# Cross-attention with adapters: early work put into the order list, one joint output adapter product, and twelve narrow products among the query pieces

## The diff under test

The loads on SyncE get an order list of their own, LOADS; the query pieces, the splits of x and the query weights, the folds and the adapter parts go into ORDER; and WINDOWS is written anew throughout, so that the order of nearly all steps shifts. Of each stack of queries and keys one of three copies is issued by ScalarE (steps q_st2, k_st2) and two by SyncE. The second sum of probabilities on GpSimd is dropped: in all four units (before, in units 0 and 3) the denominators take the third part of the probabilities straight from probs, by four further products. The adapter product of the output runs once for both batches (224 columns) instead of once per batch (112 columns), and the closing products of batch 0 move behind it. The normalisation and the splits of its result go in two halves per unit. The row of ones in k_stack is written by a DMA instead of by GpSimd. Three groups of four products of 32 x 224 (step warm), whose result is not read, stand among the query pieces.

```diff
+LOADS = {
+    "wq": (-9.88, 16.39),
+    "kvab": (9.04, 10.91),
+    "qab": (13.24, 18.82),
+    "wkv": (15.90, 30.32),
+    "ctx0": (21.12, 32.71),
+    "ctx1": (33.39, 50.65),
 }
...
-DIRECT = (0, 3)
...
+WARM = (3, 4)
...
+NORM = RH // 2
...
-FOLD_BANKS = (5, 7, 5, 7, 5, 7, 5, 7)
+FOLD_BANKS = (5, 7, 6, 5, 7, 5, 7, 5)
...
-    "fold": [(-1.35, 6.50)],
+    "q": [(-7.25, 24.07)],
+    "fold": [(17.91, 24.34)],
+    "warm": [(-6.23, 22.16)],
...
             def stack_keys(b, j):
                 c0, c1 = K_COLS[b]
                 sp.wait_ge(k_lo_set, HALVES * (b + 1))
-                for n, src in enumerate((ks_hi, ks_hi, ks_lo)):
+                for n, src in enumerate((ks_hi, ks_hi)):
...
+            def stack_keys(b, j):
+                c0, c1 = K_COLS[b]
+                act.wait_ge(k_lo_set, HALVES * (b + 1))
+                act.dma_start(kst[2 * HD:3 * HD, j:NKV:JH, c0:c1].bitcast(F32),
+                              ks_lo[j * HD:(j + 1) * HD, :, c0:c1].bitcast(F32)).then_inc(k_in[b][j], 16)
...
+            def keep_warm():
+
+                for _ in range(WARM[1]):
+                    pe.matmul(ps[0:HD, XA_BANK, 0:ROWS], x_hi[:, 0, 0:HD], x_hi[:, 0, :], start=True, stop=True)
...
+                for j in range(JH):
+                    pe.matmul(ps[j * HD:(j + 1) * HD, DEN_BANK, 0:QH], ones[:, 0:HD],
+                              probs[:, (TC * u + TC - 1) % SLOTS, j, :], start=True, stop=False)
+                pe.wait_ge(sum_half, JH * (u + 1))
+                for j in range(JH):
+                    mm = pe.matmul(ps[j * HD:(j + 1) * HD, DEN_BANK, 0:QH], ones[:, 0:HD], prob_sum[:, j, :], start=False,
+                                   stop=True)
                 mm.then_inc(den_done, 1)
...
+                dst = ps[0:LST, T_BANK, 0:ROWS]
                 for kk in range(KC):
-                    pe.matmul(dst, a_st[:, kk, :], at_hi[:, kk, b, :], start=(kk == 0), stop=False)
-                    mm = pe.matmul(dst, a_even[:, kk, :], at_lo[:, kk, b, :], start=False, stop=(kk == KC - 1))
+                    pe.matmul(dst, a_st[:, kk, :], at_hi[:, kk, :, :], start=(kk == 0), stop=False)
+                    mm = pe.matmul(dst, a_even[:, kk, :], at_lo[:, kk, :, :], start=False, stop=(kk == KC - 1))
...
             for kind, u, i in ORDER:
-                if kind == "xa":
+                if kind == "q":
+                    q_piece(i)
+                elif kind == "warm":
+                    keep_warm()
+                elif kind == "xa":
                     x_a()
```

More of the change, by code:

```diff
@@ L45 @@
 LST = 6 * R
+ONES = NKV * TOK // TR // 3
 QW = HALVES * KC
@@ new lines @@
+    "wq_hi": [(-8.25, 7.82)],
+    "wq_lo": [(-10.37, 10.03)],
+    "x_lo": [(3.19, 20.74)],
+    "q": [(-7.25, 24.07)],
+    "kvab_hi": [(4.33, 4.35)],
+    "kvab_lo": [(3.32, 6.15)],
+    "qab_hi": [(-4.53, 25.61)],
+    "qab_a": [(8.89, 21.52)],
+    "qab_b": [(-5.73, 48.36)],
+    "fold": [(17.91, 24.34)],
+    "xa": [(21.86, 22.66)],
+    "xa_hi": [(15.56, 18.60)],
+    "xa_lo": [(24.69, 24.74)],
+    "xab": [(20.29, 26.13)],
+    "q_hi": [(21.40, 23.20)],
+    "q_lo": [(38.25, 42.70)],
+    "kv_add": [(18.27, 27.78)],
@@ new lines @@
+    "kv_hi": [(12.19, 30.56)],
+    "kv_lo": [(22.92, 30.00)],
+    "q_st2": [(30.85, 53.12)],
+    "k_st2": [(42.03, 51.91), (55.10, 60.70)],
+    "q_st": [(17.32, 48.93)],
+    "res_in": [(52.32, 67.31)],
+    "o_ab_in": [(49.19, 51.41)],
+    "o_ab_hi": [(51.12, 52.91)],
+    "o_ab_lo": [(48.05, 55.81)],
+    "warm": [(-6.23, 22.16)],
+    "c_hi": [(10.34, 31.01), (34.16, 41.73)],
+    "c_lo": [(44.91, 51.76), (33.71, 59.01)],
+    "k": [(26.41, 29.54), (37.72, 49.20)],
+    "k_out": [(39.91, 46.25), (49.33, 54.44)],
@@ new lines @@
+    "k_st": [(27.40, 50.57), (54.42, 58.73)],
+    "v": [(44.53, 45.41), (49.34, 54.89), (54.57, 70.44)],
+    "v_out": [(45.71, 56.76), (58.83, 82.14), (63.70, 64.88)],
+    "nat": [(44.92, 51.64), (52.09, 61.03), (61.19, 71.17), (70.83, 83.16)],
+    "score": [(54.63, 67.88), (68.54, 82.08), (79.44, 90.10), (87.53, 110.77)],
+    "inv": [(76.47, 79.00), (84.95, 85.13), (97.66, 104.29), (128.67, 151.43)],
+    "pv": [(70.41, 72.49), (84.06, 84.76), (90.90, 103.34), (110.17, 115.84)],
+    "den": [(75.69, 78.07), (80.21, 89.67), (90.11, 106.21), (118.15, 126.46)],
@@ new lines @@
+    "norm": [(81.39, 84.34), (85.00, 85.74), (104.11, 110.22), (140.57, 155.79)],
+    "at_hi": [(82.00, 83.18), (87.93, 94.14), (106.02, 139.00), (167.63, 184.31)],
+    "at_lo": [(83.18, 86.63), (80.92, 94.44), (121.29, 123.36), (144.20, 161.76)],
+    "wo_in": [(50.13, 57.64), (72.40, 78.36)],
+    "wo_hi": [(78.44, 80.68), (74.57, 75.83), (66.25, 85.89), (60.52, 78.80), (78.55, 83.78), (93.18, 101.14),
+        (77.07, 92.20), (84.22, 89.64)],
+    "wo_lo": [(64.40, 86.57), (60.99, 92.38), (83.94, 89.81), (78.89, 81.05), (68.25, 71.14), (64.49, 122.37),
+        (67.29, 100.39), (86.67, 93.89)],
@@ L124 @@
+    "o0": [(85.57, 90.89), (92.23, 102.66), (102.45, 109.12)],
+    "o_end": [(183.53, 223.97), (185.74, 208.30)],
+    "o1": [(148.97, 199.46), (187.37, 218.32)],
+    "o_lora": [(191.84, 193.43)],
+    "ones_in": [(41.77, 46.52)],
+}
+LOADS = {
[5 more added lines that the diff above has]
+    "ctx1": (33.39, 50.65),
 }
@@ L160, in attention_order, with load_order @@
         first = [("o", b, i) for i in range(2 * RH)]
[L161 to L164, removed]
-        sequence([[(kind, 0, 0)]], WINDOWS[kind])
-    return [step for _, _, step in sorted(placed)]
+        last = [[("o", b, 2 * k + m) for k in range(RH, KC)] for m in range(2)]
+        if b == NB - 1:
+            for m in range(2):
+                last[m].append(("o_end", b, m))
+            last = [last[0] + last[1]]
+        sequence([first] + last, WINDOWS[f"o{b}"])
+    sequence([[("o_end", 0, m)] for m in range(2)], WINDOWS["o_end"])
+    sequence([[("o_lora", 0, 0)]], WINDOWS["o_lora"])
+    for kind in ("ones_in", "o_ab_in", "res_in", "o_ab_hi", "o_ab_lo"):
+        sequence([[(kind, 0, 0)]], WINDOWS[kind])
+    order = [step for _, _, step in sorted(placed)]
+    assert all(order.index(("pv", u, 0)) < order.index(("den", u, 0)) for u in range(NU))
+    assert order.index(("q", 0, len(WQ_PIECES) - 1)) < order.index(("xab", 0, 0))
+    if WARM[0]:
+        assert order.index(("warm", 0, WARM[0] - 1)) < order.index(("xa", 0, 0))
+        assert order.index(("q", 0, 0)) < order.index(("warm", 0, 0))
+    return order
+def load_order():
+    placed = []
+    for kind, n in (("wq", len(WQ_PIECES)), ("kvab", 1), ("qab", 1), ("wkv", KC), ("ctx0", KC), ("ctx1", KC)):
+        a, b = LOADS[kind]
+        placed += [(a + (b - a) * (i + 0.5) / n, kind, i) for i in range(n)]
+    return [(kind, i) for _, kind, i in sorted(placed)]
 ORDER = attention_order()
@@ L332, in build_program @@
         qab_hi = sem("qab_hi")
-        qab_lo = sem("qab_lo")
+        qa_lo = sem("qa_lo")
+        qb_lo = sem("qb_lo")
         xa_done = sem("xa_done")
@@ L378, in build_program @@
         STACK_IN = 16 * 3
+        ends = [(u, i) for kind, u, i in ORDER if kind == "o_end"]
         @block.sync
         def _(sp):
[L383 to L389, removed]
+            for kind, i in load_order():
+                if kind == "wq":
+                    n, c0, c1 = WQ_PIECES[i]
+                    k, h = n // HALVES, n % HALVES
+                    if h == 0 and c0 == 0:
+                        sp.dma_start(x_raw[:, k, :], x_t[k]).then_inc(x_in[k], 16)
+                    if i >= ACT_LOADS:
+                        sp.dma_start(wq_raw[n][:, c0:c1], wq[h, k, :, c0:c1]).then_inc(wq_in[i], 16)
+                elif kind == "kvab":
                     sp.dma_start(bkv_raw[:, :], bkv).then_inc(kvab_in, 16)
                     sp.dma_start(akv_raw[:, :], akv_t).then_inc(kvab_in, 16)
-                if n == QAB_AFTER:
+                elif kind == "qab":
                     sp.dma_start(a_raw[:, :, :], aq).then_inc(qab_in, 16)
                     sp.dma_start(b_raw[:, :], bq).then_inc(qab_in, 16)
[L395 to L399, removed]
+                elif kind == "wkv":
+                    sp.dma_start(wkv_raw[:, :, i, :], wkv[i]).then_inc(wkv_in[i], 16)
+                else:
+                    b = int(kind == "ctx1")
+                    c0, c1 = K_COLS[b]
+                    sp.dma_start(ct_raw[:, i, c0:c1], ctx_t[i, :, c0:c1]).then_inc(ctx_in[b][i], 16)
             def load_wo(k):
@@ L405, in stack_queries @@
             def stack_queries(j):
-                for n, src, split in ((0, qs_hi, q_hi_set), (2, qs_hi, q_hi_set), (1, qs_lo, q_lo_set)):
+                for n, src, split in ((0, qs_hi, q_hi_set), (1, qs_lo, q_lo_set)):
                     sp.wait_ge(split, 2 * HALVES)
@@ L446, in _ @@
                 elif kind == "o_end":
+                    before = sum(len(ADDS[b][m]) for b, m in ends[:ends.index((u, i))])
                     for n, (c0, c1) in enumerate(ADDS[u][i]):
-                        sp.wait_ge(o_added, 2 * u + i + n + 1)
```

(102 more changed lines are left out.)

146 lines of the change are left out of this document (48 added, 98 removed).

## What the kernel has to compute

```python
def lora(x, W, A, B): return x @ W + 2.0 * (x @ A @ B)
q = lora(x, Wq, Aq, Bq)          # x (16, 112, 1024), 32 heads of 32
k = lora(ctx, Wk, Ak, Bk)        # ctx (16, 375, 1024), 8 heads of 32
v = lora(ctx, Wv, Av, Bv)
attn = softmax(q @ k.T / sqrt(32)) @ v    # each key head serves 4 query heads
out = x + lora(attn, Wo, Ao, Bo)
```

## Where the time went without the edit

| what | before |
|---|---|
| time of the profiled execution | 152.34 us |
| its span, slowest core | 150.4 us (cores 145.9 to 150.4) |
| TensorE (PE) busy | 137.4 us, 91% |
| VectorE (DVE) busy | 90.8 us, 60% |
| ScalarE (ACT) busy | 75.8 us, 50% |
| GpSimd (POOL) busy | 72.5 us, 48% |
| chain that ended last | PE 52%, SyncE's queue 18%, DMA 8%, issue 7%, DVE 7%, POOL 4% |

### Its profile

How to read it: one execution, slowest core, us unless ns; L and a number is a source line. 1 busy time by engine, 2 the same in 40 slices (tenths; PEclk the granted TensorE clock), 3 DMA queues, 4 the chain that set the end, 5 groups by cost and what they waited for, 6 DMA issues and landing times.

```text
span 150.4 us, 3054 instructions; the slowest of 8 cores (145.9 to 150.4 us)
## 1 busy us (share of the span) xinstructions
PE 137.4 (91%) x868; PEld 108.5 (72%) x868; DVE 90.8 (60%) x115; ACT 75.8 (50%) x141; POOL 72.5 (48%) x62
## 2 busy tenths in 40 slices
PE   4989997987999999939999999989999999999991
PEld 4889997966999999839998853533567365547870
DVE  0266537649982025824797778886799964757012
ACT  3377579966949110200856687652778574501000
POOL 3043312594626998000002967899659996700000
PEclk9999999999999999975899999977999999999999
DMA  2999999999649897940165919995000000021012
GB/s 66 257 256 288 273 350 295 300 293 292 216 78 200 173 200 178 195 114 0 39 145 130 271 16 288 344 317 132 4 0 0 4 0 0 0 65 61 0 58 64
DMA packets 13614, 22.43 MB, mean 149 GB/s; under 512 B 1808, under 2 KB 9200, under 8 KB 13600
## 3 DMA queue, kind: packets, MB, share of 16 engines
q1 hardware_dynamic: 13312, 21.99, 53.9%
q10 hardware_dynamic: 288, 0.26, 0.5%
HBM read 16.24 MB, written 0.92 MB: 114 GB/s over the span
## 4 chain that ended last, share of the span: by engine, by line
PE 52%; SPq 18%; DMA 8%; issue 7%; DVE 7%; POOL 4%; ACT 3%; DVEq 0%; ACTq 0%
PE ps L506 8%; PE ps L602 8%; PE ps L507 8%; PE ps L508 8%; PE ps L655 7%; PE ps L642 6%; SPq L417 6%; DMA wq_raw<-wq 5%; SPq L388 4%; SPq L408 4%; POOL prob_sum L498 4%; PE ps L674 3%; DMA k_stack<-k_stage_lo 3%; SPq L386 2%; DVE wkv_lo L876 2%
## 5 line engine op out<-in xcount | busy, mean ns | idle before, releaser
L945 DVE TENSOR_REDUCE maxima<-ps 112x2 f32<-112x750 f32 x32 | 29.4, 937 | 22.0 <-PE ps L602 21.7
L492 POOL TENSOR_TENSOR prob_sum<-probs 125x448 f32<-125x448 f32 x16 | 20.4, 1296 | 26.3 <-ACT probs L848 24.8
L848 ACT ACTIVATE probs<-ps 125x448 f32<-125x448 f32 x48 | 25.0, 542 | 14.1 <-PE ps L642 13.8
L602 PE MATMUL ps<-k_stack,q_stack 96*112 96x376 f32 x64 | 18.5, 373 | 3.5 <-DMA k_stack<-k_stage_lo 2.6
L475 POOL TENSOR_TENSOR ctx_lo<-ctx_raw,ctx_hi 128x376 fp32r<-128x376 f32 (+1 forms) x16 | 16.0, 1030 | 7.7 <-ACT ctx_hi L773 7.4
L506 PE MATMUL ps<-x_hi,wq_hi 128*128 128x224 f32 x64 | 18.0, 281 | 1.5 <-DVE wq_lo L899 1.5
L642 PE MATMUL ps<-q_stack,k_stack 97*125 97x448 f32 x48 | 17.8, 393 | 0.6 <-ACT probs L848 0.5
L508 PE MATMUL ps<-x_hi,wq_lo 128*128 128x224 f32 x64 | 17.8, 279 | 0.0
L507 PE MATMUL ps<-x_lo,wq_hi 128*128 128x224 f32 x64 | 17.8, 279 | 0.0
L899 DVE TENSOR_TENSOR wq_lo<-wq_raw,wq_hi 128x512 fp32r<-128x512 f32 (+1 forms) x17 | 11.5, 681 | 8.5 <-ACT wq_hi L763 8.3
L952 DVE RECIPROCAL inverse<-ps 128x112 f32<-128x112 f32 x16 | 12.1, 814 | 7.0 <-PE ps L674 7.0
(11 more groups left out here) (87 smaller groups left out, 292.7 us busy)
## 6 DMA issues: line engine op xcount, KB each, us to landing
wo_raw<-wo SPq DMA_DIRECT2D x8, 512.0 KB, 6.8
wq_raw<-wq SPq DMA_DIRECT2D x15, 256.0 KB, 7.5
wkv_raw<-wkv SPq DMA_DIRECT2D x8, 256.0 KB, 8.8
q_stack<-q_stage_hi SPq DMA_DIRECT2D x8, 224.0 KB, 3.4
ctx_raw<-ctx_t SPq DMA_DIRECT2D x8, 188.0 KB, 8.5
ctx_raw<-ctx_t SPq DMA_DIRECT2D x8, 187.0 KB, 8.0
x_raw<-x_t SPq DMA_DIRECT2D x8, 112.0 KB, 7.2
q_stack<-q_stage_lo SPq DMA_DIRECT2D x4, 224.0 KB, 4.0
```

Source lines behind the costliest of these rows:

```text
L492: pool.tensor_tensor(prob_sum[:, j, :], probs[:, first % SLOTS, j, :], probs[:, (first + 1) % SLOTS, j, :], ALU.add).then_inc(sum_half, 1)
L602: mm = pe.matmul(ps[0:NQ, NAT_BANKS[n % 2][e], 0:NTE], qst[0:STK, h * JH + j, r, b, :], kst[0:STK, h * JH + j, cols], start=True, stop=True)
L848: act.activation(probs[:, n % SLOTS, j, :], ps[0:TR, S_BANKS[(NS * u + i) % 2], 0:QH], ACT.Exp, scale=SM).then_inc(exp_done, 1)
L945: dve.tensor_reduce(maxima[:, u % 2, 2 * i:2 * i + 2], ps[0:NQ, bank:bank + 2, off:off + NT], AX.X, ALU.max).then_inc(max_done, 1)
```

## Measured

New time over old: 1.0289, so slower.

The changed kernel takes 158.08 us, the median of 4 runs (156.18 to 159.76 us), beside 153.56 us for the kernel before (151.74 to 155.18 us, 4 runs). The ratio of the two is 1.0289, with a 95% interval of 1.0166 to 1.0412: that it is slower is clear of the noise, that it is slower by more than 2% is not. The profiled execution took 156.74 us with a span of 155.2 us on the slowest core (148.8 to 155.2 us).

What follows compares the result with a forecast made beforehand. TensorE was taken as the bound (busy 137.4 of 150.4 us). Gains of about 6.2 and perhaps 0.3 us, less costs of 1.3 and 1.5, net about 3.7 off 152.34: 148.6, with denser scores 148 us; range 144 to 153.5.

Steps and rivals of the forecast that it cites:

- TensorE bounds the kernel: Whole kernel: TensorE busy 137.4 of 150.4 us, so its gaps, low-clock stretches and added or removed products move the time.
- The wkv loads ahead of the context loads: TensorE's gap at 32 us: moving these loads ahead should take about 1 of its 1.67 us.
- A third of the stack copies on ScalarE: Gap at 64 us: last awaited copy lands about 5 us sooner, closing 2.37 us and most likely 2 us at half clock.
- the second slow stretch: From 100 to 106 us, clock 0.73, a loss of about 1.6 us; half, 0.8 us, was counted as won.
- denser scores in the new order: Score products in the new order: a little more gain, taking the forecast from 148.6 to 148 us.
- Twelve narrow products: Added on TensorE among the query pieces: 0.105 us each, a cost of 1.3 us.
- doubled denominators: Two of four units get twice the denominator products: 0.75 us per group of 8 instructions, a cost of 1.5 us.
- the joint output adapter product: Adapter product run jointly: saves perhaps 0.3 us more.
- The other side: Folds between query pieces await VectorE's banks: TensorE stalls 3 us, half clock 4 us, 156 us; slower by over 2%: 0.10.

## Review

### Why the prediction was wrong

The prediction was 148 us, faster, with a range up to 153.5 us; measured were 158.08 us and a ratio of 1.0289. The main cause of the loss, as far as the runs show it, is the new order of the steps around the border of attention units 1 and 2: TensorE is left with score and maxima products that wait for other engines, idles, and then runs at half clock (the 1.2 GHz level). Between 92 and 116 us the changed kernel loses 3.99 us by the clock (the length times what the granted clock lacks to 1) and 2.70 us idle, mean of 8 cores, against 0.21 and 1.38 us before. That such an order is enough for a loss of this kind is shown by the kernel before with the first six scores of unit 2 moved ahead of the value products of unit 1, which thereby come in one block, and nothing else: 158.94 us, ratio 1.0523 (1.0392 to 1.0654), with 4.58 us idle and 2.94 us lost by the clock in the stretch. 2.0 us of that idle time are a wait for GpSimd's low part of Wo, which the slowest core of the changed kernel does not have. That the order alone makes the loss in the changed kernel is not shown: with the scores put back there, the stretch kept 4.09 us idle and 3.15 us lost by the clock. The stretch in single rows, slowest cores of the kernel before and after (stretch, length, then busy us of TensorE, its weight loads, VectorE, ScalarE and GpSimd, each with its instructions; granted clock, DMA share, GB/s):

```profile
92.00:116.00 24.00, 22.76 (x125) 12.16 (x121) 20.34 (x22) 15.03 (x28) 20.32 (x15) 0.93 0.48 148
```

```profile
92.00:116.00 24.00, 20.50 (x113) 9.25 (x106) 15.68 (x19) 14.14 (x27) 13.82 (x9) 0.79 0.41 133
```

VectorE does less here after than before (15.68 against 20.34 us), and no engine but TensorE is busy for more than two thirds of the 24 us. In the 4 us with the most idle time, 100 to 104 us, ScalarE was close to full, though (3.75 us): high parts of Wo stand among the exponentials that TensorE waits for.

Point by point:

- *That TensorE bounds the kernel, and that its gaps, its clock and its added products make the time.* Right for gaps and clock, which hold the loss that the traces show; that the added products cost time is not shown.
- *The wkv loads ahead of the context loads win about 1 us at 32 us.* Right in kind and too small: from 24 to 44 us idle time fell by 1.96 us and the loss by clock by 0.66 us. The loads were not tried by themselves, so their share of it is open.
- *A third of the stack copies on ScalarE closes the 2.37 us gap at 64 us and its 2 us at half clock.* Wrong in its effect. Idle time from 60 to 76 us rose from 2.13 to 2.83 us, the loss by clock went from 1.08 to 0.88 us. The awaited copies did land sooner, by 3.5 us where 5 us had been counted on (TensorE's wait for them ended at 63.3 us in place of 66.8 us, means over the cores that waited), but TensorE had come to them about 2.9 us sooner too, and still waited 1.1 to 2.8 us, against 2.0 to 2.7 us before. On six cores a wait of 1.2 to 1.8 us for the first negated maximum came up behind it, which stands behind the output adapter's split in ScalarE's order; with the split put behind it, TensorE waited 3.1 us for the copies on the slowest core. ScalarE also issued the low copies of the second batch late, among its exponentials, and the last of them took 7.93 us while the residual and Wo loads were under way; issued ahead of these loads, the four copies took 2.2 us (median) in place of 6.8 us. The Trainium skill ("DMA: Bandwidth & Descriptors", the section on issuing engines not being separate DMA queues) says that copies from different issuing engines share the same 16 DMA engines and that a second issuer saves only the issuing time; the two landing times agree with it.
- *Half of the second slow stretch, 0.8 us, comes back, and denser scores in the new order give a little more.* This is the step that failed most, in sign: between 92 and 116 us the clock's loss grew by 3.78 us and idle time by 1.32 us. There was little to win, too: the 1.6 us that were to be halved had been read on the only core of eight whose clock fell there, and the mean loss was 0.21 us. The order list was read as a denser schedule, and it was not asked what TensorE still has to issue while a score waits for its exponential.
- *Twelve narrow products cost 1.3 us, doubled denominators 1.5 us.* The price of the denominators was right (8 instructions again took 0.75 us). The first term was mostly not a cost: without the twelve products 1.08 us of waits came up in their place, though the time, 157.38 us (153.37 to 158.81), lies too far apart to show it. Neither the doubled denominators nor the joint output adapter product (0.3 us to win) was tried by itself.
- *The other side: folds stall TensorE, 156 us.* The time was near by luck, the mechanism was not there: idle time from 24 to 44 us, where the folds stand, fell from 2.80 to 0.84 us.

What stays open is which steps have to go back in the changed kernel to get its clock back. With the scores of unit 2 alone put back it took 159.36 us; with the scores, the Wo loads and the output adapter's split, 155.76 us; with the denominators of unit 0 as well, 158.94 us, on another chip; in all of them 92 to 116 us kept 3.9 to 4.1 us idle and 3.0 to 4.2 us lost by clock. All of these still issue the first two thirds of a unit's value products as one block and the last third in one block with the denominators, as the changed kernel does; the kernel before issues those of units 0 and 1 in groups of eight between other products. That this bunching is what they share is read from the traces and was not tried by itself; the kernel before with early scores bunches the products too, so it does not part the two. A rival is the place of the high parts of Wo among ScalarE's exponentials, which no run moved by itself. It is not needed for such a loss (the kernel before with early scores has no such step among the awaited exponentials), but it may take part. Moving the Wo loads earlier, together with two other repairs, replaced the waits behind them by others and left 3.30 us idle and 4.41 us lost by the clock; in the kernel before with early scores, loading Wo late cost 4.65 us more.

### What to carry to other kernels

When an order list is rewritten, ask of each stretch what the busiest engine can issue while its next product waits, and keep independent products spread between the dependent ones in small groups; here moving six score products ahead of that filler, which then came in one block, cost 5% in an otherwise unchanged kernel. Do not credit a split of copies over two queues with the gap it is meant to close before looking at what stands in the second engine's own order, ahead of the copies and behind them. And repairing one named wait can merely move it: three such repairs together left the loss of 92 to 116 us in place (7.7 us, against 6.7 us without them). Read a gap on all cores before counting on it: one core's 1.6 us was a mean of 0.21 us.

### What the runs showed of the hardware that was not expected

Short waits were enough for the clock to fall. In the changed kernel's 92 to 116 us the longest single wait of TensorE on the slowest core was 1.24 us, and the granted clock was 0.50 from 104 to 112 us, the lower of its two levels; on all eight cores the mean was 0.79 to 0.86. The Trainium skill ("TensorE: Matmul & The Clock Gate", the section on a second failure mode by cycling through PSUM) tells of a kernel whose frequent short idle times between groups of products made the clock swing between its levels; the trace agrees for these cores.

How long TensorE idles does not tell, though, on which core the clock falls. In the kernel before, the one core whose clock fell in this stretch (mean 0.93) had 1.24 us of idle time, and the seven that kept 1.00 had 1.33 to 1.49 us. Its earlier wait for the key copies, at about 65 us, was 2.0 to 2.7 us long on seven cores, and the clock fell behind it on four of them. With the scores of unit 2 early in the kernel before, two cores kept 1.00 from 92 to 116 us with 5.02 and 4.33 us of idle time.

The lower clock nearly doubles the price of what follows. In that kernel the block of 24 value products took 2.46 us on a core that kept 1.00, and 4.64 us on one whose granted clock was 0.50 from 100 to 104 us, where most of the block lay.
